# Second norm combined later, first norm spaced, first pair reordered, a third product sum moved to GpSimd

### What is the reference?

```python
x = x + conv_ref(ln_c(x))                 # gate per image and channel; ln_c over 64 channels, eps 1e-6
t = to_tokens(x)                          # 16 x 3136 tokens of 64 channels
t = t + ffn_ref(ln_t(t))                  # ln_t over 64 channels, eps 1e-5

def conv_ref(x):                          # mask keeps single frequencies; the sum keeps the centre one
    y = sum of the masked, inverse-transformed image
    return x * sigmoid(relu(y @ w1.T) @ w2.T)

def ffn_ref(x):
    probs = softmax(x @ gate_w + gate_b)  # 8 experts, the two largest weights are kept
    return sum over e of we[:, e] * (gelu(x @ W1[e] + b1[e]) @ W2[e] + b2[e])
```

### Which lines change?

The slots of the steps are moved, the lead grows from 96 to 106 slots, GpSimd adds three pairs of products in each chunk instead of two, and VectorE makes five joins instead of six. In the first pair ScalarE makes the gated product and GpSimd adds it to x1 (VectorE did both in one instruction), some row steps stand in another order, and the second group's routing and the second pair's first norm are moved behind the loop's start. Each line below is as in the diff, cut to its core.

```diff
-SUMMED = (1, 3)
-JOINS = (1, 4, 3, 5, 6, 7)
-JOIN_AT = (7, 8, 9, 10, 11, 12)
+SUMMED = (1, 3, 5)
+JOINS = (1, 3, 6, 5, 7)
+JOIN_AT = (7, 9, 10, 11, 12)
-LEAD = 96
+LEAD = 106
+SECOND_LATER = 6
...
-            at["norm1", r, k] = t0 + 41 + k
-            at["add1", r, k] = t0 + 52 + 2 * k
-            at["square2", r, k] = t0 + (48 + k if k < 4 else 50 + k)
-            at["norm2", r, k] = t0 + 70 + k
-        for name, when in (("total", 48), ("hidden", 49), ("out", 50), ("gate", 51)):
+            at["norm1", r, k] = t0 + 41 + 2 * k
+            at["add1", r, k] = t0 + 58 + 2 * k
+            at["square2", r, k] = t0 + (54 + k if k < 4 else 56 + k)
+            at["norm2", r, k] = t0 + 81 + k
+        for name, when in (("total", 54), ("hidden", 55), ("out", 56), ("gate", 57)):
...
-                           ("var2", (53, 57)), ("vstore2", (54, 58)), ("vload2", (57, 61)), ("combine", (58, 62)),
-                           ("pow2a", (59, 63)), ("pow2b", (60, 64)), ("rstore2", (63, 66)), ("repeat2", (64, 67)),
-                           ("logits", (74, 79)), ("turn_l", (75, 80)), ("weights", (84, 94)), ("turn_w", (86, 96)),
-                           ("wstore", (87, 97))):
+                           ("var2", (59, 63)), ("vstore2", (60, 64)), ("vload2", (63, 67)), ("combine", (70, 74)),
+                           ("pow2a", (71, 75)), ("pow2b", (72, 76)), ("rstore2", (74, 78)), ("repeat2", (75, 79)),
+                           ("logits", (85, 90)), ("turn_l", (86, 91)), ("weights", (95, 105)), ("turn_w", (97, 107)),
+                           ("wstore", (98, 108))):
...
-            at[f"route{n}", r, 0] = t0 + 76 + n
-            at[f"route{n}", r, 1] = t0 + 85 + n
+            at[f"route{n}", r, 0] = t0 + 87 + n
+            at[f"route{n}", r, 1] = t0 + 96 + n
...
-        if r == 1 and name not in ("repeat", "store") and at[name, r, i] > BODY - LEAD + 40:
-            at[name, r, i] += 4
-    at["repeat", 1, 0] += 2
+        if r == 1 and name not in ("repeat", "store", "norm1") and at[name, r, i] > BODY - LEAD + 40:
+            at[name, r, i] += SECOND_LATER
+    for k in range(CH):
+        at["norm1", 1, k] = 3 + k
+    for k in range(RING):
+        at["repeat", 1, k] = max(at["repeat", 1, k], at["wstore", 1, 0])
...
-        at["add1", 0, k] = -77
-        at["norm2", 0, k] = -71 if k == 0 else -69
+        at["add1", 0, k] = -87
+                        ("spread2", (-82,)), ("norm2", (-81, -79, -79, -76, -74, -68, -68)),
+                        ("route0", (-77, 1, 8)), ("route1", (-76, 1, 9)), ("route2", (-75, 1, 10)),
...
+    for k in range(3, CH):
+        at["take1", 1, k] = -86
...
             def slot(m):
+                for r, k in due(m, "add1"):
+                    if r == 0:
+                        pool.wait_ge(gated, k + 1)
+                        nc.gpsimd.tensor_tensor(x1[:, 0, k, :], x1[:, 0, k, :], wy[:, k, :], ALU.add).then_inc(x1_ready, 1)
...
+                for r, _ in due(m, "rows2"):
+                    act.wait_ge(gate_ready, 1)
+                    for k in range(CH):
+                        if k == 4:
+                            act.wait_ge(rows2_psum, 3)
+                            nc.scalar.activation(u_row, cen[:, 0:HALF], ACT.Square).then_inc(mean_squared, 1)
+                        nc.scalar.activation(wy[:, k, :], xs[:, 0, k, :], ACT.Copy, scale=gate[:, 0:1]
+                                             ).then_inc(gated, 1)
...
                 for r, k in due(m, "add1"):
+                    if r == 0:
+                        continue
```

More of the change, by code:

```diff
@@ L91, in schedule @@
     for name, r, i in list(at):
-        if r == 1 and name not in ("repeat", "store") and at[name, r, i] > BODY - LEAD + 40:
-            at[name, r, i] += 4
-    at["repeat", 1, 0] += 2
+        if r == 1 and name not in ("repeat", "store", "norm1") and at[name, r, i] > BODY - LEAD + 40:
+            at[name, r, i] += SECOND_LATER
     for k in range(CH):
-        at["center1", 0, k] = -100 + k
-        at["norm1", 0, k] = -88 + k
-        at["square2", 0, k] = -88 + k
-        at["add1", 0, k] = -77
-        at["norm2", 0, k] = -71 if k == 0 else -69
@@ new lines, in schedule @@
+    for k in range(RING):
+        at["repeat", 1, k] = max(at["repeat", 1, k], at["wstore", 1, 0])
+    for k in range(CH):
+        at["center1", 0, k] = -110 + k
+        at["norm1", 0, k] = -98 + k
+        at["square2", 0, k] = -98 + k
+        at["add1", 0, k] = -87
+    for name, slots in (("rows1", (-103,)), ("spread1", (-99,)), ("total", (-91,)), ("hidden", (-90,)), ("out", (-89,)),
+                        ("gate", (-88,)), ("rows2", (-87,)), ("combine_rows", (-86,)), ("fold", (-83,)),
+                        ("spread2", (-82,)), ("norm2", (-81, -79, -79, -76, -74, -68, -68)),
+                        ("logits", (-80, -76, 6)), ("turn_l", (-78, 0, 7)),
+                        ("turn_ahead", (-73,)), ("weights", (-69, 3, 16)), ("turn_w", (1, 4, 18)),
+                        ("spread_w", (1, 1, 5, 5)), ("wstore", (1, 4, 18)), ("repeat", (2, 5, 6, 18, 20)),
[3 rows of a table added]
@@ L111, in schedule @@
         for i, slot in enumerate(slots):
             at[name, 0, i] = slot
-    for name, slots in (("load", (-101,) * 7), ("center1", (-92, -91, -90, -85, -84, -83, -82)), ("var1", (-75, -74)),
-                        ("vstore1", (-75, -74)), ("vload1", (-73, -72)), ("pow1a", (-72, -70)), ("pow1b", (-71, -69)),
-                        ("rstore1", (-68, -66)), ("repeat1", (-67, -65))):
+    for k in range(3, CH):
+        at["take1", 1, k] = -86
+    for name, slots in (("load", (-111,) * 7), ("center1", (-102, -101, -100, -95, -94, -93, -92)), ("var1", (-85, -84)),
+                        ("vstore1", (-85, -84)), ("vload1", (-83, -82)), ("pow1a", (-82, -80)), ("pow1b", (-81, -79)),
+                        ("rstore1", (-78, -76)), ("repeat1", (-77, -75))):
@@ L235, in build @@
                              "rows2_psum", "row_steps", "gw_folded"))
-        pool_steps = sem("pool_steps")
+        pool_steps, gated, mean_squared = sem("pool_steps"), sem("gated"), sem("mean_squared")
         scol_ready, combined, w_spread_psum, w_spread = (
@@ L322, in turn_l_bank, with last_part @@
         def turn_l_bank(r, gi):
-            return cen if (r, gi) == (0, 1) else misc
+            return y[:, 0, :] if (r, gi) == (0, 1) else misc[:]
+        def last_part(r, gi):
+            return 1 if group_no(r, gi) == 1 else G * groups(r)[gi][1] * NE // 128
         def spread_w_bank(e):
@@ L419, in slot @@
                     if rest:
-                        sp.dma_start(rows[128 * whole:128 * whole + rest, :], wgt_t[0:rest, whole, :]
+                        sp.dma_start(rows[128 * whole:128 * whole + rest, :], wgt_t[0:rest, last_part(r, gi), :]
                                      ).then_inc(w_stored[gi], 16)
@@ L562, in slot @@
                                          ).then_inc(gelu_done, 1)
-                for r, k in due(m, "center1"):
+                for r, _ in due(m, "rows2"):
[6 more added lines that the diff above has]
+                                             ).then_inc(gated, 1)
+                for r, k in due(m, "center1") + due(m, "take1"):
+                    if r == 1 and k >= 3 and not due(m, "take1"):
+                        continue
                     if r:
@@ L604, in slot @@
                     nc.scalar.activation(vr2[0:32 * n, gi, :], misc[0:32 * n, 0:N], ACT.Copy).then_inc(v2_ready, 1)
-                for r, _ in due(m, "rows2"):
-                    act.wait_ge(rows2_psum, 3)
-                    nc.scalar.activation(u_row, cen[:, 0:HALF], ACT.Square).then_inc(row_steps, 1)
                 for r, _ in due(m, "fold"):
@@ L644, in slot @@
                         act.wait_ge(w_stored[2], w_stores(0, 2))
-                    if (r, gi) == (0, 1):
+                    if (r, gi) == (0, 2):
                         act.wait_ge(w_spread_psum, SPREAD)
@@ L651, in slot @@
                     if rest:
-                        last = nc.scalar.activation(wgt_t[0:rest, whole, :],
+                        last = nc.scalar.activation(wgt_t[0:rest, last_part(r, gi), :],
                                                     misc[0:rest, whole * P:(whole + 1) * P], ACT.Copy)
@@ L730, in slot @@
                         lg[:, 0:cols, :].rearrange("p (q t i) e -> p q t (i e)", q=n, t=T),
-                        turn_l_bank(r, gi)[0:P, :].rearrange("p (t q c) -> p q t c", t=T, q=4)[:, 0:n, :, 0:IMG * NE],
+                        turn_l_bank(r, gi)[0:P].rearrange("p (t q c) -> p q t c", t=T, q=4)[:, 0:n, :, 0:IMG * NE],
                         gb[:].rearrange("p i e -> p (i e)").unsqueeze(1).unsqueeze(1).to_broadcast([P, n, T, IMG * NE]),
@@ L812, in slot @@
                     rsqrt(r_row, v_row).then_inc(rows1_ready, 1)
-                for r, _ in due(m, "combine_rows"):
                     dve.wait_ge(rows1_ready, 2)
```

(31 more changed lines are left out.)

### What did one profiled run look like?

One profiled execution on the slowest core, in us unless ns is written; L12 is line 12 of the kernel. 1 busy time (PEld: TensorE's weight loads), 2 busy tenths in 40 slices (PEclk: granted clock), 3 DMA queues, 4 the chain that ended last, 5 costly groups with the idle time before them and its releaser, 6 DMA issues.

```text
span 1038.2 us, 14665 instructions
## 1 busy us (share of the span) xinstructions
PE 916.6 (88%) x4644; PEld 322.3 (31%) x4644; DVE 664.6 (64%) x1300; ACT 550.7 (53%) x729; POOL 390.7 (38%) x348
## 2 busy tenths in 40 slices
PE   7678769899799979999699997999979997999997
PEld 3342223233233323333233332333223332333332
DVE  5548444886477754786448864578547775586666
ACT  4244436465465635656365563655546563455553
POOL 0221073523625255441546245171362525521111
PEclk9888979999899989999899998999989999999999
DMA  6055764497737968188773978459782795848650
GB/s 159 3 133 138 163 155 113 112 227 178 182 75 152 233 166 192 37 190 197 171 179 77 205 176 194 112 122 222 178 186 66 162 221 122 187 101 191 155 121 27
DMA packets 52930, 155.22 MB, mean 150 GB/s; under 512 B 25712, under 2 KB 41592, under 8 KB 45944
## 3 DMA queue, kind: packets, MB, share of 16 engines
q1 hardware_dynamic: 52856, 154.31, 64.7%
HBM read 138.78 MB, written 15.50 MB: 149 GB/s over the span
## 4 chain that ended last, share of the span: by engine, by line
PE 49%; issue 15%; DMA 12%; POOL 10%; DVE 7%; SPq 5%; ACT 2%; DVEq 0%; POOLq 0%; ACTq 0%
PE z L973 20%; PE y L1115 20%; DMA vt<-v_rows 8%; DMA v_rows<-vr 4%; POOL r L485 4%; POOL wy L543 3%; SPq L384 3%; DVE wy L720 3%; PE cen L1102 2%; POOL r L511 1%; DVE x L801 1%; SPq L441 1%; PE misc L1048 1%; DVE xs L860 1%; PE misc L938 1%
## 5 line engine op out<-in xcount | busy, mean ns | idle before, releaser
L561 ACT ACTIVATE g<-z,b1t 128x896 f32<-128x896 f32 x448 | 434.8, 1004 | 377.7 <-PE z L973 377.7
L720 DVE SCALAR_TENSOR_TENSOR wy<-y,b2t,wb 128x448 f32<-128x448 f32 x448 | 304.1, 680 | 271.7 <-PE y L1115 269.2
L1115 PE MATMUL y<-g,w 128*64 128x448 f32 x1792 | 397.6, 561 | 67.1 <-DVE wy L720 66.7
L973 PE MATMUL z<-xs,w1c 64*128 64x448 f32 x1792 | 409.9, 577 | 0.0
L543 POOL TENSOR_TENSOR wy<-wy 128x448 f32<-128x448 f32 x112 | 149.5, 1335 | 381.7 <-DVE wy L720 381.7
L801 DVE TENSOR_TENSOR x<-x,wy 128x448 f32<-128x448 f32 x336 | 212.1, 631 | 74.2 <-POOL wy L543 74.0
L973 PEld LDWEIGHTS z<-xs,w1c 64*128 64x128 f32 x1792 | 158.2, 191 | 248.8 <-issue 172.9
L1115 PEld LDWEIGHTS y<-g,w 128*64 128x64 f32 x1792 | 111.7, 138 | 301.7 <-issue 169.0
L485 POOL TENSOR_TENSOR r<-vt,neg_half 128x14 f32<-128x14 f32 (+2 forms) x28 | 75.0, 2687 | 51.8 <-DMA vt<-v_rows 51.8
L511 POOL TENSOR_TENSOR r<-vt,neg_half 128x14 f32<-128x14 f32 (+2 forms) x28 | 65.6, 2351 | 1.1
L537 POOL TENSOR_TENSOR xs<-x,rb 128x448 f32<-128x448 f32 x49 | 60.0, 1253 | 0.6 <-DMA rb<-r_rows 0.6
(11 more groups left out here) (138 smaller groups left out, 362.0 us busy)
## 6 DMA issues: line engine op xcount, KB each, us to landing
wb<-w_rows SPq DMA_DIRECT2D x108, 896.0 KB, 10.5
x<-in_x_dram SPq DMA_DIRECT2D x56, 224.0 KB, 5.7
rb<-r_rows SPq DMA_DIRECT2D x28, 448.0 KB, 6.1
out_dram<-x SPq DMA_DIRECT2D x56, 224.0 KB, 10.4
rb<-r_rows SPq DMA_DIRECT2D x28, 336.0 KB, 4.8
wb<-w_rows SPq DMA_DIRECT2D x12, 224.0 KB, 4.6
v_rows<-vr SPq DMA_DIRECT2D x56, 7.0 KB
v_rows<-vr SPq DMA_DIRECT2D x56, 5.2 KB
```

The costliest lines, as they stand in the source:

```text
L561: nc.scalar.activation(g[:, m % GBUF, :, :], z[:, m % 2, :, 0:N], ACT.Gelu, bias=b1t[:, e:e + 1]).then_inc(gelu_done, 1)
L720: nc.vector.scalar_tensor_tensor(out=wy[:, e, :], in0=y[:, e % 2, 0:N], scalar=b2t[:, e:e + 1], in1=wb[:, j % WBUF, e, :], op0=ALU.add, op ...
L973: last = nc.tensor.matmul(z[:, s % 2, i, 0:N], w1c[part, e, :], xs[part, r % XBUF, k, :], start=True, stop=True)
L1115: last = nc.tensor.matmul(y[i * C:(i + 1) * C, s % 2, 0:N], w2[:, e, :], g[:, s % GBUF, i, :], start=True, stop=True)
```

### How long did it take before?

| | |
|---|---|
| median of 3 runs | 1038.35 us (1036.5 to 1043.99) |
| profiled execution, its own time | 1040.4 us |
| its span | 1038.2 us |
| TensorE busy | 916.6 us, 88% |
| VectorE busy | 664.6 us, 64% |
| ScalarE busy | 550.7 us, 53% |
| GpSimd busy | 390.7 us, 38% |

### What was expected?

TensorE was taken to bound the kernel. From 1038 us, 68 removed (54 middle pairs, 10 first pair, 4 reordering) and 24 given back made 994; it predicted 992 us, range 965 to 1022.

### Faster or slower?

The kernel now needs 4.2% less time.

The changed kernel takes 996.8 us (median of 4 runs, 992.83 to 997.75) against 1039.41 us before. The ratio is 0.958, 95% interval 0.953 to 0.962: faster by 42.6 us.

A forecast was written before the change was run, and what follows sets the result against it.

The forecast's parts named there:

- Removed: Second norm's combine eleven slots after its sums, not five: 54 us off six middle pairs, about 10 us off the first.
- The slow clock behind a stall: TensorE's matmuls restarted after the load stall run at a lower granted clock: 2 us removed from each of six middle pairs.
- Given back: Second norm's products fall in the next pair's power slots on GpSimd; late sums and logits delay TensorE, 24 us.
- the 4 us of backlog a pair: Part of GpSimd's 8 us backlog guessed to reach TensorE through late sums and logits, in each of six pairs.
- Spacing the first norm: First norm's products spaced out, taking a burst off VectorE: worth 1 us per pair at most.
- The third sum on GpSimd: A third sum per chunk: 56 more GpSimd adds of 1.34 us, 75 us busy, mostly in its idle time.
- The first pair's reordering: First pair's steps reordered: may give 4 us before the loop.
- The strongest way to be not faster: Whole GpSimd backlog plus slow clock, about 11 us, reaches TensorE in six pairs: 1036 us; within 1% 0.08, slower 0.05.

### Why was the prediction right, and which of its steps were not?

The time came out at 996.8 us, within the range of 965 to 1022 and 5 us above the forecast of 992; the forecast's own sum gave 994. The main cause is shown: the second norm's combine, the step in which GpSimd works on the sums loaded back from DRAM, was moved behind its loads. In the kernel before GpSimd came to it five slots after the sums and waited (113 us in the whole run), with the pair sums that VectorE needs queued behind. With the combine alone put eleven slots behind its sums in the kernel before (the sums and all steps ahead of them six slots earlier), the kernel took 976.3 us; with it alone put back to five slots in the changed kernel, 34 of the 42.6 us were lost again.

**Removed, forecast 54 us in six middle pairs and 10 us in the first.** Right in mechanism, and in size where the combine alone was moved in the kernel before: the loop, from the first to the last Gelu, went from 970.8 to 905.3 us, 65.5 us against the 64 forecast. By the starts of the pairs' first Gelu, the third to the sixth pair became 39.4 us shorter together (9.8 each, 9 forecast), the seventh 9.2, the first 12.7; only the second, 4.2 us, fell short. A middle pair had idled TensorE 13.1 us and now 4.0, and its granted clock rose from 0.96 to 1.00, the level of 2.4 GHz throughout. The slow clock behind a stall, for which the forecast took 2 us a pair, is in the trace: in the kernel before, eight matmuls just after a stall took 3.29 us and eight later ones 1.71, at granted clocks of 0.50 and 1.00, the levels of 1.2 and 2.4 GHz (the last figure but two of each view; a few other matmuls overlap them):

```profile
390.70:394.00 3.30, 3.30 (x12) 1.20 (x12) 1.22 (x2) 1.01 (x1) 2.41 (x2) 0.50 0.58 145
```

```profile
396.58:398.30 1.72, 1.72 (x11) 0.70 (x12) 0.74 (x2) 0.72 (x1) 0.83 (x1) 1.00 0.94 209
```

Three details of this step were off. The forecast named one load of some 10 us; of a pair's two waits that load ends one, and the other, 8.6 us in the third pair, ends with a load of 2 us that had to wait for a store of 7.1 us. Six slots are 13 us of a middle pair in the kernel before (121.8 us for 56 slots), not some 11; either covers the load. And undone inside the changed kernel the move was worth 34 us, about half: there the second group's load takes 1.9 us, and only one of the pair's two combines waits.

That GpSimd's program order carries the wait on is plainest in the first pair before, where GpSimd sat 20.48 us ahead of the combine, and the sum for which VectorE waited 15.79 us came behind it, after the combine and one power:

```profile
132.17 0.24 POOL L499 TENSOR_TENSOR cross<-vt,twice 128x28 f32<-128x28 f32 x1 [20.48 <-DMA vt<-v_rows]
...
133.76 2.60 POOL L511 TENSOR_TENSOR r<-vt,neg_half 128x14 f32<-128x14 f32 x1
...
136.32 1.13 POOL L543 TENSOR_TENSOR wy<-wy 128x448 f32<-128x448 f32 x1
...
137.48 0.62 DVE L801 TENSOR_TENSOR x<-x,wy 128x448 f32<-128x448 f32 x1 [15.79 <-POOL wy L543]
```

The Trainium skill, "PSUM — Partial Sum Buffer", section "Engine vs sequencer instructions", says that the queues of ScalarE, VectorE and GpSimd are strictly first in, first out; the trace agrees.

**Given back, forecast 24 us through GpSimd's backlog where powers and products meet.** The total was near, and that is in part luck: the changed kernel's loop is 21.1 us longer than that with the combine alone moved (926.4 against 905.3), but half of it came from elsewhere. The step that failed is the 4 us of backlog a pair, twice too much. In the changed kernel, with its first norm's products in a row, the next pair's powers were moved behind the second norm's products; five pairs became 1.6 to 2.5 us shorter, some 10 us in all by the loop and 6 by the medians. The work was there as forecast: in the fourth pair of the changed kernel GpSimd waited 3.5 us for the first norm's sums, which the forecast had not counted, and then worked 17 us with hardly a gap. VectorE waited only 2.8 us for the sum behind it, and TensorE 0.3 us for a product at the logits. The other half of the 21.1 us is not shown to be the backlog.

**Spacing the first norm, forecast as at most 1 us a pair won and left out of the sum.** Wrong, and probably in sign. With the seven products in a row again the changed kernel took 987.7 us, 9.1 us less by the medians and 4.7 by the loop, where like pairs of one execution differ by up to 1.8 us. The burst on VectorE that the spacing takes away was not what cost time. By what the spacing would cost it was not isolated.

**The third sum on GpSimd, forecast as mostly hidden.** Right: with two sums the changed kernel took 997.5 us, and the kernel before with three 1042.0. In the changed kernel a GpSimd add takes 1265 ns and a VectorE add of the same size 641, a factor of 1.97 (1335 and 631 in the kernel before, 2.12). The Trainium skill, "GPSIMD Engine Reference", section "Elementwise — side-by-side cycle accounting", states 1.96 for a longer add; the trace agrees closely in the changed kernel. Neither engine bounds the loop (VectorE is busy for 65% of the changed kernel's span and GpSimd for 46%, TensorE for 92%), and the trade moved nothing that can be measured.

**The first pair's reordering, forecast 4 us before the loop.** Not shown. The first Gelu started at 54.9 us in the changed kernel and 58.0 before; but in four experiments with the same steps ahead of the loop it started at 55.2, 58.9, 59.2 and 59.4, and in two without the reordering at 58.3 and 59.1.

**The strongest way to be not faster, the whole backlog with a slow clock after it at 11 us a pair.** It did not come: a middle pair of the changed kernel idles 6.1 us in all, at a granted clock of 1.00.

Of the 21.1 us given back, some 10 lie in the backlog and perhaps 5 in the spacing by the loops' lengths, and 6 stay unassigned among the first pair's steps, the third sum and the other moved slots.

### What carries over to other kernels?

On an engine that works in program order, a step that needs a transfer's result belongs as many slots behind the issue as the transfer takes, a store ahead of a load counted in, and what it holds up may be another engine's work, two links away from the one that shows the idle time. When a change bundles such a move with others, time the move alone: here the move alone was worth some 64 us and the bundle 43. Before two groups of steps are moved in a schedule that repeats, look at which slots they share with the next repetition's steps.

### What was not expected of the hardware?

Before the loop, executions of the same steps differ by about 4 us, and TensorE's granted clock goes with it. Two stretches of the changed kernel (busy times as above, then the granted clock):

```profile
20.00:25.00 5.00, 5.00 (x64) 3.26 (x66) 3.57 (x14) 2.60 (x5) 0.00 (x0) 0.67 0.15 10
25.00:30.00 5.00, 3.42 (x39) 1.94 (x38) 1.93 (x13) 3.43 (x8) 1.22 (x2) 1.00 0.00 0
```

The same stretches of the changed kernel with two sums, whose steps ahead of the loop are the same:

```profile
20.00:25.00 5.00, 4.45 (x60) 2.82 (x62) 4.06 (x14) 2.54 (x5) 0.00 (x0) 0.62 0.17 14
25.00:30.00 5.00, 4.51 (x18) 1.48 (x14) 1.31 (x9) 1.41 (x4) 0.00 (x0) 0.70 0.00 0
```

Both fall below the full clock in the first stretch. One is back at 2.4 GHz in the second, the other partly at the lower level of 1.2 GHz, and enters its loop at 58.9 instead of 54.9 us. What decides between the two is not shown.
